# A depthwise convolution with squeeze-and-excitation gates and a 1x1 mix: the unit of work goes from a whole image of two channels to half an image of four

## What was changed

- The unit of the convolution is now four channels over half an image (a "quad": channels 2q, 2q+1 of each half of the channels), 16 quads for a half image, 64 for a core. A core's work is four half images, called chunks. The number of matmuls and their shapes stay.
- The gates of an image are computed when its first half is convolved. The second half's share of the channel means is not taken from its convolved values: VectorE sums windows of the raw input (`sum_x`, three operations a quad) and weighs them with sums of the taps (`tables`, once). The inputs of the convolution now lie in 18 buffers, so that all of a second half can be in SBUF while the first half is convolved.
- The mix of chunk k runs beside the convolution of chunk k+1, in eight steps, for k = 0, 1 and 2; chunk 3's eight steps run alone at the end. In each step TensorE issues the mix in two turns with half of a quad's convolution behind each.
- Y holds half an image of all channels, half its former size. An image has one set of mix weights for all partitions instead of two.
- Loads of residual tiles 0 to 3 stand between the input loads of the second chunk; seven late residual buffers lie over the input buffers.

```diff
-    NB = KB * JB
-    NP = N * PAIRS
-    LAST = N - 1
-    BOX = ROWS * COLS
-    HALF = BOX // 2
+    UH = KB // HALVES
+    XH = (UH + 1) * KB1
+    assert XQ == 2 * XH and QUADS == 2 * SPAN
+    NB = UH * KB
+    CHUNKS = N * HALVES
+    NQ = CHUNKS * QUADS
+    BLK = ROWS * PW
...
+    XS = QUADS + 2
     MAIN = 5
     Z = 4 * NB
-    REG = HC * NB
+    E = NB // SPAN
...
+        def quad_of(i):
+            k, t = i // QUADS, i % QUADS
+            return t if k % 2 == 0 else t // 2 + SPAN * (t % 2)
...
+        ALL = N * STEPS
+        TAIL = ALL - SPAN
+        RES = [xres[:, k] for k in range(MAIN)] + [late[:, BN + Z * k:BN + Z * k + Z] for k in range(LATE)]
+        assert LATE * Z <= XTN
+        res_buf, loads = [], [0] * NR
+        for u_ in range(ALL):
+            b_ = u_ % MAIN if u_ < TAIL else MAIN + u_ - TAIL if u_ < ALL - 1 else (TAIL - MAIN) % MAIN
+            loads[b_] += 1
+            res_buf.append((b_, loads[b_]))
...
+        def kept(k, i):
+            if k % 2 == 0:
+                return bass.AP(Y, i // 2 * 2 * NB + i % 2, [[YN, P], [2 * E, SPAN], [2, E]])
+            return bass.AP(Y, i // 2 * 2 * E + i % 2, [[YN, P], [Z, SPAN], [2, E]])
...
+        AWAY = {0: RES[MAIN - 1], 2 * SPAN: late[:, BN + QUADS * XQ:BN + QUADS * XQ + Z]}
...
+            def load_x(i):
+                if i >= NQ:
                     return
-                need(sp, conv_done, 2 * (p - XS) + 2)
-                sp.dma_start(patch(p), blocks[p // PAIRS, p % PAIRS, :, 0:XN]).then_inc(x_loaded[p % XS], 16)
-            def load_box(p):
-                if p >= PAIRS:
+                before = i - XS
+                need(sp, conv_done, 2 * before + 2)
+                if before >= 0 and before // QUADS % 2 == 1:
+                    sp.wait_ge(x_summed, 3 * (before // QUADS // 2 * QUADS + before % QUADS) + 2)
+                n, half = i // QUADS // HALVES, i // QUADS % HALVES
+                sp.dma_start(patch(i), blocks[n, half, quad_of(i)]).then_inc(x_loaded[slot(i)], 16)
...
+                b, count = res_buf[u]
+                if b >= MAIN:
+                    sp.wait_ge(conv_done, 2 * (NQ - QUADS + late_free(b)) + 2)
+                    sp.wait_ge(x_summed, 3 * (CHUNKS // 2 * QUADS))
+                if b >= MAIN and Z * (b - MAIN + 1) > QUADS * XQ:
+                    sp.wait_ge(mix_done, 2 * 2 * SPAN + 2)
+                if count > 1:
+                    sp.wait_ge(out_stored[b], 16 * (count - 1))
...
+            for i in range(XS, NQ + QUADS):
+                load_x(i)
+                if i in (XS + 3, XS + 6, XS + 9, XS + 12):
+                    load_res((i - XS) // 3 - 1)
+                u = (i - XS - QUADS) // 2
+                if i > XS + QUADS and (i - XS) % 2 == 1 and 1 <= u < TAIL - 3:
                     if u == 1:
                         sp.wait_ge(mix_done, 2)
                     load_res(u + 3)
-                if t in (3, 5, 8, 11):
-                    load_res((3, 5, 8, 11).index(t))
-            for u in range(TAIL + 3, N * STEPS):
-                load_res(u)
+                for v in range(TAIL, ALL - 1):
+                    if i - XS == NQ - QUADS + late_free(MAIN + v - TAIL):
+                        load_res(v)
+            load_res(ALL - 1)
...
+            def evacuate(i):
+                k, t, q = i // QUADS, i % QUADS, quad_of(i)
+                if k:
+                    u = SPAN * (k - 1) + t // 2
+                    if u in AWAY:
+                        act.wait_ge(tz_done, 2 * u + 2)
                     else:
-                        act.wait_ge(mix_done, 2 * v + 2)
+                        act.wait_ge(mix_done, 2 * u + 2)
                 for a in range(2):
-                    ch = HC * h + c + a
-                    act.wait_ge(conv_done, 2 * p + a + 1)
-                    nc.scalar.activation(kept(n, c + a, h),
-                                         ps_conv[:, (2 * p + a) % 4].rearrange("p (j m k) -> p m k j", j=JB, k=2),
-                                         ACT.Identity, bias=cbias[:, ch:ch + 1], accum_out=sums[:, ch:ch + 1]
-                                         ).then_inc(evac_done, 1)
+                    c = 2 * q + a
+                    act.wait_ge(conv_done, 2 * i + a + 1)
+                    bank = ps_conv[:, (2 * i + a) % 4].rearrange("p (m e) -> p m e", m=SPAN)
+                    if k % 2 == 0:
+                        nc.scalar.activation(kept(k, c), bank, ACT.Identity, bias=cbias[:, c:c + 1],
+                                             accum_out=sums[:, c:c + 1]).then_inc(evac_done, 1)
...
+            def tables():
+                for q in range(1, QUADS):
+                    dve.wait_ge(box_loaded[q], 64)
+                dve.wait_ge(first_summed, 2 * FIRST)
+                for t in range(2):
+                    reach = BLK if t == 0 else KEPT - BLK
+                    taps = bass.AP(boxes, BLK * t, [[PAIRS * 2 * KEPT, P], [KEPT, 2 * PAIRS], [1, reach]])
+                    nc.vector.reduce_sum(tapsum[:, :, t], taps, axis=AXIS).then_inc(tables_made, 1)
+                dve.wait_ge(tables_made, 2)
+                dve.wait_ge(fc1_loaded, 16)
+                for a in range(2):
+                    rows = slice(BLK * a, BLK * a + BLK)
+                    for j in range(2):
+                        dst = bass.AP(wtap, wtap[rows].offset + 4 * j, [[R * 4 * PAIRS, BLK], [4 * PAIRS, R], [8, QUADS], [1, 4]])
+                        src = bass.AP(tapsum, tapsum[rows].offset + 4 * j, [[4 * PAIRS, BLK], [0, R], [8, QUADS], [1, 4]])
+                        w = bass.AP(fc1s, fc1s[rows].offset + HC * j + a, [[R * C + R, BLK], [C, R], [2, QUADS], [0, 4]])
+                        nc.vector.tensor_tensor(dst, src, w, ALU.mult).then_inc(tables_made, 1)
...
+            def sum_x(i):
+                k, t = i // QUADS // 2 * QUADS + i % QUADS, i % QUADS
+                dve.wait_ge(x_loaded[slot(i)], x_count(i))
+                x = XQ * slot(i)
+                rows = 2 * (UH + 1)
+                nc.vector.reduce_sum(inner[:, :], bass.AP(xT, x + 1, [[XTN, P], [KB1, rows], [1, KB - 1]]), axis=AXIS
+                                     ).then_inc(x_summed, 1)
+                dve.wait_ge(x_summed, 3 * k + 1)
+                nc.vector.tensor_tensor(
+                    lines[:, :, :, :].rearrange("p j b u -> p b j u"),
+                    bass.AP(inner, 0, [[rows, P], [0, 2], [UH + 1, 2], [1, UH + 1]]),
+                    bass.AP(xT, x, [[XTN, P], [KB, 2], [XH, 2], [KB1, UH + 1]]), ALU.add).then_inc(x_summed, 1)
+                dve.wait_ge(x_summed, 3 * k + 2)
+                nc.vector.reduce_sum(wins[:, quad_of(i)].rearrange("p (l t) -> p l t", t=2),
+                                     bass.AP(lines, 0, [[2 * rows, P], [UH + 1, 4], [1, 2], [1, UH]]), axis=AXIS
+                                     ).then_inc(x_summed, 1)
+            def gate_head(n):
+                u = STEPS * (n - 1)
+                end = 2 * QUADS * (2 * n - 1)
+                at = SE * (n - 1)
+                dve.wait_ge(x_summed, 3 * QUADS * n)
+                if n == 1:
+                    dve.wait_ge(tables_made, 11)
+                nc.vector.tensor_tensor(prodx[:, :, :], bass.AP(wins, 0, [[8 * QUADS, P], [0, R], [1, 8 * QUADS]]), wtap[:, :, :],
+                                        ALU.mult).then_inc(se_step, 1)
+                dve.wait_ge(se_step, at + 1)
+                nc.vector.reduce_sum(rest[:, :, 0:1], prodx[:, :, :], axis=AXIS).then_inc(se_step, 1)
+                dve.wait_ge(evac_done, end - 2)
+                dve.wait_ge(se_step, at + 2)
+                nc.vector.tensor_tensor(prodx[:, :, 0:HC - 2], bass.AP(sums, 0, [[HC, P], [0, R], [1, HC - 2]]),
+                                        fc1h[:, :, 0:HC - 2], ALU.mult).then_inc(se_step, 1)
+                dve.wait_ge(se_step, at + 3)
+                nc.vector.reduce_sum(rest[:, :, 1:2], prodx[:, :, 0:HC - 2], axis=AXIS).then_inc(se_step, 1)
+                dve.wait_ge(evac_done, end)
+                nc.vector.tensor_tensor(rest[:, :, 2:4], bass.AP(sums, HC - 2, [[HC, P], [0, R], [1, 2]]), fc1h[:, :, HC - 2:HC],
+                                        ALU.mult).then_inc(se_step, 1)
+                dve.wait_ge(se_step, at + 5)
+                nc.vector.reduce_sum(part[:, :], rest[:, :, :], axis=AXIS).then_inc(se_step, 1)
+                z_in(u, 0)
+                dve.wait_ge(se_sum, n)
+                nc.vector.scalar_tensor_tensor(out=hid[:, :], in0=ps_se[:, 0:R], scalar=1.0 / HW, in1=hid_bias[:, :],
+                                               op0=ALU.mult, op1=ALU.add).then_inc(se_step, 1)
+                dve.wait_ge(se_step, at + 7)
+                nc.vector.scalar_tensor_tensor(out=prod2[:, :], in0=hid[:, :], scalar=0.0,
+                                               in1=fc2r[:, 0:R], op0=ALU.max, op1=ALU.mult).then_inc(se_step, 1)
+                dve.wait_ge(se_step, at + 8)
```

(187 more changed lines are left out.)

274 lines of the change are left out of this document (101 added, 173 removed).

## The computation

```python
# x: (16, 64, 256, 256) float32, C = 64, hidden size of the gates 4
xm = dwconv(x, w7, b7, 3) + dwconv(x, w5, b5, 2) + dwconv(x, w3, b3, 1)   # depthwise, same size
y = mean(xm, axis=(2, 3))
y = relu(y @ fc1_w.T + fc1_b)
y = sigmoid(y @ fc2_w.T + fc2_b)                                         # one gate for each channel
x_se = xm * y[:, :, None, None]
return einsum('nchw,oc->nohw', x_se, w1x1) + b1x1[None, :, None, None] + x
```

## The kernel as it stood

| what | value |
|---|---|
| time, median of 3 runs (lowest to highest) | 382.86 us (382.63 to 383.51) |
| the profiled execution's own time | 386.05 us |
| its span (slowest core) | 384.3 us |
| PE busy | 340.8 us, 89% |
| VectorE (DVE) busy | 158.1 us, 41% |
| ScalarE (ACT) busy | 100.0 us, 26% |
| moved by DMA | 108.24 MB, mean 282 GB/s |
| one pair's input, its load | 544.5 KB, 63 on the sync queue, 1 on ScalarE's |
| one residual tile, one output tile | 1024 KB each, 32 of each |
| boxes, their loads | 60 of 56 KB |
| chain that ended last | PE 65%, DMA 29%, DVE 2% |

### Profiler output for the unedited kernel

The page is one execution under the profiler, slowest core; times in us unless marked ns, Lnnn a source line. Parts: engine busy times, 40 slices in busy tenths (PEclk is TensorE's granted clock), DMA queues, the critical chain, the costliest instruction groups (busy, mean ns, idle before and its releaser), DMA issues.

```text
span 384.3 us, 7090 instructions; the slowest of 8 cores (372.2 to 384.3 us)
## 1 busy us (share of the span) xinstructions
PE 340.8 (89%) x3106; PEld 115.2 (30%) x3106; DVE 158.1 (41%) x159; ACT 100.0 (26%) x263; POOL 6.1 (2%) x23
## 2 busy tenths in 40 slices
PE   6799999999999999999999998979998879877530
PEld 2333333333333323333333332323332222212100
DVE  0200000000000454555555542544469999975950
ACT  1134334434443613333333331333330000000000
POOL 6000000000000000000000000000000000000000
PEclk9789999999999999999999998999999687665755
DMA  7798989695955559999999999999999999999995
GB/s 120 251 265 232 265 247 299 181 313 167 318 174 171 161 189 298 290 337 314 325 322 320 330 328 307 300 318 291 324 331 329 298 322 314 333 318 327 354 368 217
DMA packets 27778, 108.24 MB, mean 282 GB/s; under 512 B 10788, under 2 KB 10980, under 8 KB 19556
## 3 DMA queue, kind: packets, MB, share of 16 engines
q1 hardware_dynamic: 22772, 73.51, 65.6%
q10 hardware_dynamic: 4976, 34.29, 23.2%
HBM read 73.54 MB, written 34.24 MB: 281 GB/s over the span
## 4 chain that ended last, share of the span: by engine, by line
PE 65%; DMA 29%; DVE 2%; issue 1%; DVEq 1%; ACTq 0%
PE ps_conv L540 52%; DMA xT<-in_blocks 13%; DMA xres<-in_residual 10%; PE ps_mix L561 9%; DMA out_tiles<-xres 6%; PE ps_conv L561 2%; DVE Y L413 1%; PE ps_mix L574 1%; DVE xres L421 1%; DVEq L52 1%; PE ps_mix L517 0%; PE ps_mix L512 0%; ACTq L379 0%; PE ps_mix L515 0%; PE ps_mix L569 0%
## 5 line engine op out<-in xcount | busy, mean ns | idle before, releaser
L540 PE MATMUL ps_conv<-xT,boxes 64*64 64x512 f32 (+3 forms) x2048 | 234.3, 608 | 8.3 <-DMA xT<-in_blocks 8.3
L368 ACT ACTIVATE Y<-ps_conv,cbias 128x512 f32<-128x512 f32 x128 | 91.3, 728 | 183.4 <-PE ps_conv L540 95.7
L540 PEld LDWEIGHTS ps_conv<-xT,boxes 64*64 64x64 f32 (+3 forms) x2048 | 80.7, 127 | 159.0 <-issue 150.3
L421 DVE SCALAR_TENSOR_TENSOR xres<-ps_mix,ob,xres 128x1024 f32<-128x1024 f32 x40 | 49.4, 1277 | 78.5 <-PE ps_mix L561 76.4
L413 DVE STREAM_TRANSPOSE Y<-Y 128x1024 f32<-128x1024 f32 x62 | 73.4, 1223 | 0.0
L561 PE MATMUL ps_mix<-Y,w 32*64 32x512 f32 x736 | 62.1, 685 | 9.0 <-DVE Y L413 8.9
L456 DVE TENSOR_TENSOR ps_mix<-sums,fc1s 128x248 f32<-128x248 f32 x2 | 0.8, 425 | 109.0 <-ACT Y L368 108.9
L561 PE MATMUL ps_conv<-Y,w 32*64 32x512 f32 x256 | 32.3, 866 | 7.4 <-DVE Y L413 7.4
L561 PEld LDWEIGHTS ps_mix<-Y,w 32*64 32x64 f32 x736 | 18.4, 143 | 51.6 <-issue 44.5
L368 ACT ACTIVATION_READ_ACCUMULATOR Y<-ps_conv,cbias 128x1 f32 x128 | 24.7, 193 | 0.0
L561 PEld LDWEIGHTS ps_conv<-Y,w 32*64 32x64 f32 x256 | 8.8, 169 | 29.7 <-issue 23.9
(11 more groups left out here) (40 smaller groups left out, 19.7 us busy)
## 6 DMA issues: line engine op xcount, KB each, us to landing
xT<-in_blocks SPq DMA_DIRECT2D x63, 544.5 KB, 6.0
xres<-in_residual SPq DMA_DIRECT2D x23, 1024.0 KB, 23.5
out_tiles<-xres ACTq DMA_DIRECT2D x23, 1024.0 KB, 12.1
late<-in_residual SPq DMA_DIRECT2D x9, 1024.0 KB, 38.7
out_tiles<-late ACTq DMA_DIRECT2D x9, 1024.0 KB, 19.7
boxes<-slides_scratch SPq DMA_DIRECT2D x60, 56.0 KB, 4.6
xres<-in_first SPq DMA_DIRECT2D x2, 336.0 KB, 5.9
slides_scratch<-xres SPq DMA_DIRECT2D x2, 294.0 KB
```

What stands on the lines that cost most here:

```text
L368: nc.scalar.activation(kept(n, c + a, h), ps_conv[:, (2 * p + a) % 4].rearrange("p (j m k) -> p m k j", j=JB, k=2), ACT.Identity, bias=cbi ...
L421: nc.vector.scalar_tensor_tensor(out=part_, in0=banks[:, 2 * b:2 * b + 2].rearrange("p t e -> p (t e)"), scalar=ob1[:, 0:1], in1=part_, op ...
L540: last = mm(ps_conv[HALF * j:HALF * j + reach, (2 * p + a) % 4], taps, window, start=(rb == 0 and t == 0), stop=(rb == 1 and t == 1))
```

## Expected

DMA was to bound the kernel until 257 us (104, then 153), TensorE chunk 3 (73, to 330), VectorE the last steps (40, plus a 3 us store): 373 us, trimmed to 371 for loads done ahead and larger packets; range 357 to 385.

## On the chip

Slower: a run takes 7.3% more time than it did.

The changed kernel takes 411.48 us (median of 4 runs, 409.55 to 413.96), against 383.19 us for the kernel before on the same chips: ratio 1.0735, 95% interval 1.0662 to 1.0807. It is slower by 7.4%, or 28.2 us. The profiled execution took 410.39 us, its slowest core spans 408.6 us. Times are medians of all executions; ratios leave out the executions in which a die's cores ran longer at a lower granted clock.

The account below looks back on a forecast made before the run.

Parts of the forecast that it names:

- the sum of the stages: Whole kernel: four consecutive stages, ending at 104, 257, 330 and 373 us, with 371 us as the forecast.
- the gates' own 7 us: After the first image's last input: the last window sums and the gates add some 7 us, giving 104.
- the second stage: Chunks 1 and 2 convolved, 16 steps: DMA moves 50 MB at 318 GB/s, 157 us, less loads done ahead, 153.
- The first stage: Start until the first gates: 26 MB at 257 GB/s, last input near 97 us, with sums and gates 104.
- VectorE work, which has room: Whole kernel: the change adds VectorE work, which was taken to fit into that engine's spare time; no size given.
- The second gates: Between convolving chunks 2 and 3: no time of their own in the forecast, chunk 3 following directly at 257 us.
- The other side: Both gates: waits for late inputs idle TensorE 15 us more, giving 386 us; slower had a chance of 0.11.
- The third and the last stage: Chunk 3: TensorE's 8 steps, 73 us; then 8 steps alone at VectorE's 5.0 us, 40 us, plus a 3 us store.
- The gain itself: Whole kernel: stores start after half an image and 8 steps instead of 16 remain at the end; faster 0.86.

## Review

### Why the prediction was wrong

The forecast was 371 us (357 to 385), faster; the changed kernel takes 411.5, slower by 7.4%.

**The main cause.** The change makes TensorE stop twice until all inputs of a second half image have landed and are summed: 39.3 us at the first gates, 15.9 us at the second. With the window sums left out, so that no gate waited for an input, the kernel took 382.4 us instead of 411.5 (ratio to the kernel before 0.995 instead of 1.0735, 30 us), which is the whole loss. The two waits cost in two ways.

- The first is paid through the DMA engines, which set the pace from there to the second gates (0.98 busy at 324 GB/s from 140 to 260 us). Behind the wait all input buffers are full and no output is ready, and they stand idle for 16.4 us between 110 and 140 us. The last input of the second image is late by that. With the first image's sums alone left out the wait shrank by 32.8 us, but 13.0 us were won; that input landed 12.6 us earlier.
- The second is paid by TensorE. Behind it all inputs are loaded and TensorE sets the pace, so its own wait counts. With the second image's sums alone left out that wait fell from 15.9 to 1.2 us, and 18.6 us were won.

The step that failed is the sum of the stages: it took each at the full rate of its slowest engine from its first microsecond, and let the gates cost nothing but the last sums and the gates' own operations. Step by step, on the profiled core:

| stage | forecast, us | measured, us |
|---|---|---|
| until the first gates' sum | 104 | 116 |
| chunks 1 and 2, until the second gates' sum | 153 | 170 |
| chunk 3 | 73 | 78 |
| last 8 steps and store | 43 | 45 |

(The forecast's 104 us go on to the end of the gates, 119 us here; the gates' own 7 us were right. Its stages add up to 373 us, and it said 371.)

- *That DMA sets the pace of the second stage, and how fast:* right. From 140 to 260 us the DMA share was 0.98 at 324 GB/s (forecast 318). TensorE was busy for 119.55 of these 120 us too, living off inputs loaded ahead.
- *The first stage:* the rate was right and the bytes were not. The forecast read 257 GB/s off the kernel before, hoped for a little more, and had 26 MB land by 97 us. The last input landed at 111.8 us, when 29.0 MB had been moved at a mean of 259 GB/s. The 3 MB more are 11.5 us: up to three inputs of the next chunk, issued right behind the last one and moved beside it, and 1.5 MB of filters and parameters and their way into the small matrices, which the sum had left out. The mean hides two rates: 222 GB/s from 12 to 60 us, where 54 of the 60 loads of boxes now stand (34 before), and 304 from there on.
- *"VectorE work, which has room":* wrong at both gates. A busy share of 41% over the whole span hid that the work falls into one chain there. At the first gates it can't start before the boxes have landed at 69.8 us, takes 10.8 us for the tables and 1.8 us for each of 16 inputs, and so ends at 112 us even if no input is late. With four residual tiles moved behind the inputs the wait shrank by 4 us only, and the time hardly moved (409.2 us). At the second gates it is 6.8 us of the 15.9. The Trainium skill says of `tensor_reduce`, in "VectorE: DVE Perf Modes", the perf-mode tier table, that it has only the 1x mode. The trace fits that, without showing a mode: the sum over 1054 float32 elements took 1.24 us, 1.2 ns an element, as a transpose of 1024 did with 1.22 us.
- *The second stage:* the largest miss. Its 50 MB were right, and so was their rate; the missing 17 us are the 16.4 us for which the DMA engines stood idle behind the first gates. The sum even took 4 us off for what was loaded ahead. But what is loaded ahead during a wait is what fills the buffers and stops the DMA engines afterwards.
- *The second gates:* the sum gave them nothing. Input reads 18 quads ahead hid for 120 us that DMA was behind: TensorE went at 9.3 us a step and lived off the stock. The gates call in the debt, since they need the last input, issued at 257.2 us and landed 24 us later. With 8.4 MB of stores left out the last inputs landed 6 to 9 us after their issue, and the wait fell from 15.9 to 6.8 us.
- *The other side:* the forecast's counter-case let both gates wait for late inputs and TensorE idle for 15 us in all: 386 us. Its mechanism was the right one, its size was not. TensorE idles for 55 us at the two gates, at a cost of 30.
- *The third and the last stage:* near. TensorE's eight steps took 72.2 us from their first mix to the first one of the last stage (forecast 73), with one quad of 5.5 us ahead that the sum left out. The last stage is right within 2 us partly by luck: its steps go at 4.6 us and not 5.0, but the first of them takes 8.
- *The gain itself:* it wasn't there to be had. Even with no wait for inputs, and the first store at 95 us instead of 140, the kernel took 382.4 us, ratio 0.995 to the kernel before. The 17.5 us for which the DMA engines had stood idle before the first stores were won, and 23.5 us were given back from 330 to 380 us, at a share of 0.53. There the last load has landed by 338 us, and what is left is one store of 1 MB for each step. VectorE makes a step in 4.6 us, and that is 226 GB/s at most. In the kernel before, the last load landed at 372 us of 384, and the share of the last 84 us was 0.94. With 14 transposes left out too the time fell by 7 us more.

On full buffers the Trainium skill has a reading rule in "Perfetto Trace Analysis", Optimization Strategy: the same gap, repeating for a stretch of the kernel on the engine that should be saturated, can mean that SBUF is short of room for the next tile. Here the gap on the DMA engines that costs time comes once, right behind a wait in which all 18 input buffers filled. That more buffers would close it is not shown, as no run had more.

### What to carry to other kernels

Price a new wait by what sets the pace behind it. Where that is DMA, count how long the DMA engines will stand idle because of the wait, and look for that idle time *behind* it, when buffers are full. Where it is a compute engine, its own wait is the price. A deep queue of prefetched inputs doesn't make a late stream harmless if some later step needs its last element: the debt is hidden until then and paid at once. And a share of busy time over the whole span says nothing about work that one barrier gathers into one place; follow that engine from its earliest possible start to the barrier.

### What the runs showed of the hardware

- At the same DMA share of 0.88 the stretch from 12 to 60 us moved 257 GB/s in one kernel and 222 in the other, the one with more loads in pieces under 512 bytes in that stretch. From 12 to 60 us 7668 of 9355 packets were that small in the slower one, 4615 of 6801 in the faster. A DMA share is not a rate.
- TensorE's granted clock was 0.50 (1.2 GHz) while it waited from 80 to 110 us, and a quad's 32 matmuls right after the wait took 4.97 us against 3.73 before it: so the restart costs little over 1 us, next to a wait of 39 us.
